# Second attention's score steps two per expert, its output projection and LayerNorm in the middle of the expert loop

**Profiler page.** The page is one execution under the profiler, slowest core; times in us unless marked ns, Lnnn a source line. Parts: engine busy times, 40 slices in busy tenths (PEclk is TensorE's granted clock), DMA queues, the critical chain, the costliest instruction groups (busy, mean ns, idle before and its releaser), DMA issues.

```text
span 5031.0 us, 67750 instructions
## 1 busy us (share of the span) xinstructions
PE 3834.2 (76%) x23040; PEld 2502.7 (50%) x23040; DVE 3439.6 (68%) x5985; ACT 2091.8 (42%) x3715; POOL 599.1 (12%) x452
## 2 busy tenths in 40 slices
PE   3587778787787887778777787877778877787866
PEld 2354546455463554536455463554536545464534
DVE  2267686776868667686676867667686676867767
ACT  0243444533345343354433445343453533445343
POOL 0001102011020100202011020110202011020101
PEclk7788888887888888888888888878888888888888
DMA  4111110112121021220112211021210212211100
GB/s 90 29 32 29 31 31 17 23 25 34 29 32 29 4 34 29 32 31 7 29 30 32 31 28 23 14 34 29 32 31 4 32 29 32 31 19 21 23 2 3
DMA packets 82081, 135.90 MB, mean 27 GB/s; under 512 B 14202, under 2 KB 75794, under 8 KB 76946
## 3 DMA queue, kind: packets, MB, share of 16 engines
q1 hardware_dynamic: 81684, 130.87, 16.3%
HBM read 87.83 MB, written 42.99 MB: 26 GB/s over the span
## 4 chain that ended last, share of the span: by engine, by line
PE 52%; DVE 20%; issue 18%; ACT 6%; POOL 2%; DMA 1%; SPq 1%; DVEq 0%; POOLq 0%; ACTq 0%
PE ps_bc L705 8%; PE ps_am L570 5%; PE ps_bb L751 5%; DVE sb_hst L1141 5%; PE ps_sc L520 3%; DVE sb_mx L973 2%; PE ps_bc L727 2%; PE ps_sc L518 2%; PE ps_bc L729 2%; PE ps_bc L728 2%; PE ps_sc L545 2%; PE ps_am L572 2%; PE ps_bb L681 2%; DVE sb_dbu L1167 2%; DVE sb_hst L1150 2%
## 5 line engine op out<-in xcount | busy, mean ns | idle before, releaser
L705 PE MATMUL ps_bc<-sb_hst,sb_ident 128*128 128x512 f32 x1024 | 608.6, 725 | 243.7 <-DVE sb_hst L1150 243.7
L1141 DVE TENSOR_TENSOR_SCAN sb_hst<-sb_da,sb_dbu 128x1024 f32<-128x1024 f32 x256 | 598.3, 2337 | 5.0 <-ACT sb_da L1508 2.9
L973 DVE TENSOR_REDUCE sb_mx<-ps_sc 128x4 f32<-128x1024 f32 (+1 forms) x384 | 459.3, 1220 | 194.3 <-PE ps_sc L520 191.7
L518 PE MATMUL ps_sc<-sb_mask_qk,sb_identb 128*128 128x128 bf16 x2048 | 408.4, 260 | 195.9 <-DVE sb_mx L973 109.9
L1410 ACT ACTIVATE sb_tmp<-ps_sc 128x768 f32<-128x768 f32 x512 | 411.6, 811 | 310.7 <-PE ps_sc L551 305.5
L1657 POOL TENSOR_TENSOR sb_nb_acc<-sb_nb_acc,sb_brow 128x512 f32<-128x512 f32 x256 | 335.2, 1309 | 1241.2 <-ACT sb_brow L1542 1241.2
L705 PEld LDWEIGHTS ps_bc<-sb_hst,sb_ident 128*128 128x128 f32 x1024 | 208.9, 220 | 482.9 <-DVE sb_hst L1150 323.6
L520 PE MATMUL ps_sc<-sb_ks,sb_qs 72*128 72x256 bf16 (+1 forms) x2048 | 422.6, 296 | 0.0
L751 PE MATMUL ps_bb<-sb_down,sb_hst 128*128 128x128 f32 x2048 | 306.0, 295 | 119.0 <-DVE sb_hst L1233 106.3
L1508 ACT ACTIVATE sb_da<-sb_dt,sb_decay 128x510 f32<-128x510 f32 x512 | 338.8, 712 | 113.3 <-DVE sb_hst L1141 113.1
L518 PEld LDWEIGHTS ps_sc<-sb_mask_qk,sb_identb 128*128 128x128 bf16 x2048 | 242.9, 120 | 274.6 <-DVE sb_mx L973 146.0
(11 more groups left out here) (220 smaller groups left out, 7546.1 us busy)
## 6 DMA issues: line engine op xcount, KB each, us to landing
part_scratch<-sb_parts SPq DMA_DIRECT2D x288, 128.0 KB, 2.4
sb_qs<-part_scratch SPq DMA_DIRECT2D x128, 256.0 KB
sb_ks<-part_scratch SPq DMA_DIRECT2D x128, 256.0 KB
sb_xin<-in_x SPq DMA_DIRECT2D x16, 256.0 KB, 3.0
sb_qs<-part_scratch SPq DMA_DIRECT2D x32, 128.0 KB
sb_ks<-part_scratch SPq DMA_DIRECT2D x32, 128.0 KB
out_y<-sb_nb_acc SPq DMA_DIRECT2D x16, 256.0 KB, 2.4
sb_da<-in_w SPq DMA_DIRECT2D x1, 1024.0 KB
```

Of the source, the lines that this page charges most:

```text
L518: mm(dst[:, (j + 1) * n - P:(j + 1) * n], identb[:, :], mask_qk[:, :], start=True, stop=False, skip_group_check=True)
L705: last = mm(bc.buf("y")[:, d * T:(d + 1) * T], ident[:, :], hsr.buf(use)[:, j * T:(j + 1) * T], start=False, stop=(g == NCH - 1 and j == 1))
L973: V.tensor_reduce(mx[:, 2 * s + qt, h0:h0 + 2 * T // n], sc.buf(use).rearrange("p (h k) -> p h k", k=n), AX.X, ALU.max, negate=True).then_ ...
L1141: V.tensor_tensor_scan(hsr.buf(use), dar.buf(use), dbr.buf(use), 0.0, ALU.mult, ALU.add)\
```

**Timings so far.**

| what | value |
|---|---|
| median of 3 runs | 5033.48 us (5032.8 to 5035.5) |
| the profiled execution's own time | 5032.79 us |
| its span in the trace | 5031.0 us |
| TensorE (PE) busy | 3834.2 us, 76% |
| VectorE (DVE) busy | 3439.6 us, 68% |
| ScalarE (ACT) busy | 2091.8 us, 42% |
| GpSimd (POOL) busy | 599.1 us, 12% |
| mean granted TensorE clock | 0.833 of full speed |
| chain that ended last | PE 52%, DVE 20%, issue 18%, ACT 6% |

**Computes.**

```python
x = x + _L0_attn_ref(_layernorm(x))          # attention 0: 16 heads of 8, RoPE, causal
x = x + _L0_ffn_ref(_layernorm(x))           # x + attention(layernorm(x)): attention 1
                                             # x + moe_mlp(layernorm(x)): 8 experts, 2 chosen
x = x + _L1_attn_ref(_layernorm(x))          # Mamba: 16 states, scan over the tokens
x = x + _L1_ffn_ref(_layernorm(x))           # 16 experts of width 128, 4 chosen
...
# in the last: every expert is computed, the four chosen are weighed and summed
gu = einsum('bsh,ehn->bsen', hidden_states, gate_up_proj) + gate_up_bias
gate = minimum(gu[..., :inter], LIMIT); up = clip(gu[..., inter:], -LIMIT, LIMIT)
activated = (up + 1.0) * gate * sigmoid(gate * ALPHA)
down = einsum('bsek,ekh->bseh', activated, down_proj) + down_bias
```

**Change tried.** Two lists of positions are altered, nothing else. The steps of the second attention from number 2 on stood one per expert at experts 0 to 12, with two at expert 3. They stand two per expert at experts 0 to 6. `OUT1_AT` goes from 13 to 7: the last turn of values stands at the end of expert 6, the turn of the output at 7, the projection at 8, and the LayerNorm's last step at 9. Every engine computes the same operations as before.

```diff
-ATTEND_AT = [[2], [3], [4], [5, 6], [7], [8], [9], [10], [11], [12], [13], [14], [15]] + [[]] * (E1 - 13)
-OUT1_AT = 13
+ATTEND_AT = [[2, 3], [4, 5], [6, 7], [8, 9], [10, 11], [12, 13], [14, 15]] + [[]] * (E1 - 7)
+OUT1_AT = 7
```

**Outcome.** The edit cost 2.0% of the run time.

The changed kernel took 5132.98 us (median of 4 runs, 5130.63 to 5135.59), the kernel before 5034.42 us: a ratio of 1.0196, 95% interval 1.0179 to 1.0214, 98.6 us slower. The forecast was 5088 us with a range of 5040 to 5125, so the direction was right and the size was missed. Of 19 runs of the kernel before taken beside the first four experiments, six took 4991 to 5012 us, at a mean granted clock of 0.841 to 0.848 instead of 0.832 to 0.834; that widens the intervals of those ratios and moves the ratios themselves (1.0156 is given where the medians make 1.0106), so sizes in us are taken from medians.

The account below looks back on a forecast made before the run. TensorE was taken to pace experts 0 to 12, VectorE those without a step. Per stage 4.6 plus about 4, less 4 to 5, was netted to +3.7 us, 55 us in all: 5088 us, range 5040 to 5125.

Parts of the forecast that it names:

- The main cause: Expert loop: experts 7 to 12 fall only from 3.86 to 3.16 us, added steps cost 1.44 each; 4.6 us lost per stage.
- What holds the bare expert: Experts without an attention step: VectorE sets their pace at 3.16 us, though TensorE needs only 2.4.
- The waits of the projection: Around the output projection: some 20 us for three experts move to experts 7 to 9 nearly as they are.
- Half clock behind the projection: Behind the projection: clock at 0.50, two or three experts lose 1.6 us each, about 4 us more per stage.
- the seam gives back 4 to 5 us: Between stages: LayerNorm's 2.07 us leaves, last down projection falls from 2.07 to about 1.0, plus a little more: 4 to 5 back.
- its own loop terms: Expert loop, per stage: 4.6 us from experts losing their step and about 4 us from half clock behind the projection.

Follow-up runs that it names:

- the first four experiments: Changed kernel with LayerNorm's last step back, 5134.91 us; with projection back at experts 13 to 15, 5087.50; loads and first product halved, kernel before 4977.05, changed kernel 5030.49.

**Why the prediction had the direction right and the size wrong.**

The change packed the second attention's steps two per expert into experts 0 to 6 and brought the attention's output projection and LayerNorm forward to experts 7 to 9. It made the kernel 98.6 us slower, 5034.4 to 5133.0 us. 5088 us had been forecast, 3.7 us for each of 15 merged stages; the trace shows 6.8 (303.79 to 310.61).

**The main cause, forecast with nearly the right size: 4.6 us per stage.** Six attention steps moved from experts that had no other to experts that already had one. With one step an expert is paced by TensorE at 3.86 us. A second step adds the whole 1.44 us (measured 5.30), but taking the only step away saves just 0.7, since a bare expert takes 3.17 us, although 3.86 less 1.44 leaves 2.4 us of TensorE's work in it. With the steps packed and the projection left at experts 13 to 15 the expert loop took 71.95 us against 67.39: 4.56 more, and the kernel 5087.5 us. That is two thirds of the 6.8. The figures behind the forecast's 4.6 make 4.4 (six times 0.74). Counted in the trace, the intervals from the load of expert 1 to that of expert 8 grew by 10.6 us and the later ones fell by 6.05, since turns and waits that the forecast did not count moved along with the steps; they cancel in the difference.

**What holds the bare expert was named wrongly.** VectorE's total work was said to set the 3.17. It is the single PSUM buffer of the gate and up projection: TensorE fills it (from 3023.44 to 3025.14, when VectorE starts to read, 1.70 us), VectorE's two loads free it (to 3026.54), and TensorE starts the next at 3026.60. The round is 3.16 us. Timeline of TensorE after:

```profile
3023.44 0.50 PE L727 MATMUL ps_bc<-sb_yhh,sb_guh 128*128 128x512 f32 x1 [0.32 <-DVE sb_hst L1220]
...
3025.14 1.16 PE L751 MATMUL ps_bb<-sb_down,sb_hst 128*128 128x128 f32 x8
3026.60 0.50 PE L727 MATMUL ps_bc<-sb_yhh,sb_guh 128*128 128x512 f32 x1 [0.31 <-DVE sb_hst L1220]
```

With VectorE's two products on half the tokens, some 0.5 us of its work less, the pace stayed at 3.17 and VectorE waited 0.66 us per expert for TensorE. With loads and first product on half the tokens the two loads took 0.88 us instead of 1.40, and the pace fell by as much, 0.53, to 2.64; the change's cost went from 98.6 to 53.4 us. The forecast gave the right number by taking it from the last pair, where the same round runs; that was luck as far as the reason goes. The row there already showed VectorE idle 0.31 us for TensorE before each load, which an engine that sets the pace would not be. The Trainium skill, "Perfetto Trace Analysis", section "Matmuls", says that independent matmul groups should rotate through different PSUM banks, so that one is emptied while the next is computed; by that advice the round is what a single buffer costs, and the trace agrees: TensorE's fill and VectorE's loads never overlap in a bare expert. No run tried a second buffer.

**The waits of the projection did not move as they were: 0.6 us more.** The forecast moved them "nearly as they are". The last turn of values and its wait now stretch a two-step expert (8.10 us against 6.28 without it), while at experts 13 to 14 they would have cost 1.24 over a bare one.

**Half clock behind the projection: forecast 4 us, measured 2.0, together with the LayerNorm's last step.** The clock did fall to 0.50 there, for 6.8 us, and the two intervals behind the projection take 8.37 us instead of 6.33. Not two or three experts were slowed by 1.6 us, but one by 1.8 and the next by 0.25. The LayerNorm's last step lies in the first of them, where VectorE works without a gap but for 0.21 us, so its 2.08 us alone would stretch it about as much (an estimate from these rows). With that step put back at the end of the stage the two intervals still took 8.08 us, 1.75 more than at full clock, and the kernel 5134.9. Each hides the other, so their costs must not be added.

**The step that failed: the seam gives back 4 to 5 us. All that lies outside the expert loop gave 0.36.** The forecast counted 2.07 us for VectorE's LayerNorm step leaving the seam between stages, and 1 us for the last down projection there at full clock. The step had run beside that down projection, and VectorE now idles 2.51 us where it had been; putting it back there changed nothing (5134.9 against 5133.0 us). Before the down projection TensorE is idle for 2.02 us after the change, too; the clock falls in that stretch, and in 13 of 15 stages the projection still takes 2.07 us. The slow spell at the seam got only 3.5 us shorter (17.1 from 20.6), and half clock over the whole stage stayed at 99.0 us. And even full clock would not have brought the next stage's first turn forward: it starts 4.08 us after VectorE's last product before and 4.01 after (means of the 13 boundaries inside the loop), and 3.98 in the stage in which the down projection took 1.15 us. With loads and first product halved that projection took 1.13 to 1.15 us in all merged stages, and the turn still came 3.97 us behind. Only at the boundary ahead of the loop, where no engine branches back, does it count: there the turn comes 3.36 us behind with a down projection of 2.08 us and 2.45 with one of 1.16.

The sum from the trace: 4.56 for the bare experts, 2.04 behind the projection, 0.58 for the turn, 0.36 back from the rest of the stage: 6.8 us. Two errors of opposite sign met in the forecast: with its own loop terms and nothing back at the seam it would have said 5034 + 15 x 8.6 = 5163 us, too high by 30 instead of too low by 45. Its terms, 4.6 and 4 less 4 to 5, make 3.6 to 4.6 us, of which it took the low end.

Open: the rest of the stage, whose instructions are the same, is 1.2 us shorter than before with the packed steps and the late projection. It goes with the time at half clock, 88.7 us per stage there and 99.0 before. With the steps two at every other expert, stages of 87.7 us at half clock spend 233.61 us outside the loop and stages of 96.6 us spend 236.36, with the same instructions. No run sets the clock alone, so how much it costs is not shown. The kernel before itself took 4991 to 5012 us in six of 19 runs, at a mean clock of 0.841 to 0.848; none of these was traced.

**What to carry to other kernels.**

When filler work is spread over the rounds of a loop, ask what a round takes without it: below that floor, taking filler away saves less than adding it elsewhere costs, and in this case it did so whether the bare rounds stood in a row or alternated. Read the floor as a round through a buffer, fill plus handoff plus drain, before putting it down to an engine's sum of work; here an idle entry of a few tenths before the "limiting" engine's first operation told the two apart. And count an operation's leaving, or its getting faster, as a gain only if the next thing waited for it: look at what released the instruction behind the gap, not at what filled it.

**What the runs showed of the hardware that was not expected.**

- TensorE's clock fell twice per stage where it had fallen once around the experts' end: within the 3.65 us without a matmul behind the projection, and again in the 2.02 us of idle time ahead of the last down projection, although the 13 us before that had been 87% busy at full clock (11.29 of 13.00 us). Of the 15 merged stages in the trace 13 had their last down projection at 2.07 us and two at 1.15, with the same idle time of 2.0 us before it; one of these two stages took 308.6 us (load of expert 0 to the next) instead of 310.6, the other is the first.
- The same kernel can settle in stages of two lengths: with VectorE's products halved, stages of 305.8 and 308.6 us alternate, with the same instructions.
- Inside the loop VectorE starts the next stage 2.36 to 2.64 us after the start of the last down projection on TensorE before, and 2.14 to 2.44 us after, though it had nothing left to do in the changed kernel. It is no earlier where that projection takes 1.15 us (2.15 us). At the first boundary, which has no branch back, it began at once in the changed kernel, ahead of that down projection (550.87 against 551.01). The engines seem to meet at the branch; that was not tested.
